# Loading ten weight matrices whole into three staging places instead of in thirty pieces into five

### Which function is being tuned?

```python
# L0, for l in range(2)
m_left  = einsum('bsh,oh->bso', h, W_left[l])
m_right = einsum('bsh,oh->bso', h, W_right[l])
u_left, u_right = einsum('bih,bjh->bij', h, m_left) / temper, einsum('bih,bjh->bij', h, m_right) / temper
u = u_left * adj_tri + u_left * diag_mask + u_right * swapaxes(adj_tri, 1, 2)
delta_exp_u = exp(u) * adj
attention = delta_exp_u / (sum(delta_exp_u, axis=2, keepdims=True) + 1e-10)
h_lin = einsum('bsh,oh->bso', h, W_lin[l]) + b_lin[l]
h = relu(layer_norm(matmul(attention, h_lin), ln_a[l], ln_b[l]))
# L1, 12 heads
q, k, v = x @ Wq.T, x @ Wk.T, x @ Wv.T + bv
p = softmax(q k^T * scale + 2 adj), rows of zeros left out
out = (p v) @ Wo.T + bo
# whole
h = maximum(layernorm(x), 0); x = x + L0(h, adj)
h = maximum(layernorm(x), 0); x = x + L1(h, adj)
```

### What does the change do?

The host lays out each weight as 128 rows of 3x384 floats, so that one transfer brings a whole weight, 576 KB, with 4.5 KB contiguous for each partition. There are three places for them: a new tile weight_room, the front of prob_t and the front of prob. Weight k goes to place k modulo 3, and from the fourth on its load waits until the weight before it in that place is split (by threes of piece_lo). A split of a piece now waits for the whole weight. The eight vectors lie in one tile and come in one transfer with 12 KB for each partition. The order of the splits on ScalarE and VectorE is unchanged, as is the order of the other loads; the size reserved by dynamic_dma_scratch_size is set to 1024.

```diff
         w_hi = {k: sb(f"w_hi_{k}", [P, KC, H], F32R) for k in WEIGHTS}
         w_lo = {k: sb(f"w_lo_{k}", [P, KC, H], F32R) for k in WEIGHTS}
-        ln_a = [sb(f"ln_a{l}", [P, H]) for l in range(LAYERS)]
-        ln_b = [sb(f"ln_b{l}", [P, H]) for l in range(LAYERS)]
-        b_lin = [sb(f"b_lin{l}", [P, H]) for l in range(LAYERS)]
-        b_v = sb("b_v", [P, H])
-        b_o = sb("b_o", [P, H])
+        vecs = sb("vecs", [P, VECTORS, H])
+        b_lin, ln_a, ln_b = ([vecs[:, 2 * i + l, :] for l in range(LAYERS)] for i in range(3))
+        b_v, b_o = vecs[:, 6, :], vecs[:, 7, :]
...
         pieces = [(k, c) for k in WEIGHTS for c in range(KC)]
-        stages = [prob_t[:, :, :, :].rearrange("p a b c -> p (a b c)")[:, i * H:(i + 1) * H] for i in range(5)]
-        piece_loaded = [ctx.enter_context(nc.semaphore(f"piece_loaded{i}")) for i in range(len(stages))]
+
+        room = [sb("weight_room", [P, KC * H])[:, :],
+                prob_t[:, :, :, :].rearrange("p a b c -> p (a b c)")[:, 0:KC * H],
+                prob[:, :, :, :].rearrange("p a b c -> p (a b c)")[:, 0:KC * H]]
+        weight_loaded = [ctx.enter_context(nc.semaphore(f"weight_loaded{i}")) for i in range(len(room))]
+
+        def stage(i):
+
+            k, c = divmod(i, KC)
+            slot = k % len(room)
+            return room[slot][:, c * H:(c + 1) * H], weight_loaded[slot], 16 * (k // len(room) + 1)
+
...
-            def load_piece(i):
-                if i >= len(stages):
-                    sp.wait_ge(piece_lo, i - len(stages) + 1)
-                k, c = pieces[i]
-                sp.dma_start(stages[i % len(stages)], w[WEIGHTS.index(k), c * P:(c + 1) * P, :])\
-                    .then_inc(piece_loaded[i % len(stages)], 16)
+            def load_weight(k):
+                if k >= len(room):
+                    sp.wait_ge(piece_lo, KC * (k - len(room) + 1))
+                sp.dma_start(room[k % len(room)], w[k]).then_inc(weight_loaded[k % len(room)], 16)
 
...
             load_x(0)
-            for i in range(3 * KC):
-                load_piece(i)
-            for i, t in enumerate([b_lin[0], b_lin[1], ln_a[0], ln_a[1], ln_b[0], ln_b[1], b_v, b_o]):
-                sp.dma_start(t[:, :], vec[i:i + 1, :].to_broadcast([P, H])).then_inc(vec_loaded, 16)
+            for k in range(3):
+                load_weight(k)
+            sp.dma_start(vecs[:, :, :].rearrange("p i h -> p (i h)"), vec[0:1, :].to_broadcast([P, VECTORS * H]))\
+                .then_inc(vec_loaded, 16)
             load_adj_n(0)
             load_adj_tr(0)
             load_residual(0)
             load_x(1)
-            for i in range(3 * KC, len(pieces)):
-                load_piece(i)
+            for k in range(3, len(WEIGHTS)):
+                load_weight(k)
...
             def split_piece(i):
                 k, c = pieces[i]
-                act.wait_ge(piece_loaded[i % len(stages)], 16 * (i // len(stages) + 1))
-                act.activation(w_hi[k][:, c, :], stages[i % len(stages)], ACT.Copy).then_inc(piece_hi, 1)
+                src, loaded, value = stage(i)
+                act.wait_ge(loaded, value)
+                act.activation(w_hi[k][:, c, :], src, ACT.Copy).then_inc(piece_hi, 1)
 
...
             def split_piece(i):
                 k, c = pieces[i]
+                src = stage(i)[0]
                 dve.wait_ge(piece_hi, i + 1)
-                dve.tensor_tensor(w_lo[k][:, c, :], stages[i % len(stages)], w_hi[k][:, c, :].bitcast(F32),
+                dve.tensor_tensor(w_lo[k][:, c, :], src, w_hi[k][:, c, :].bitcast(F32),
                                   ALU.subtract).then_inc(piece_lo, 1)
 
             def split_later_piece(i):
                 k, c = pieces[i]
-                dve.wait_ge(piece_loaded[i % len(stages)], 16 * (i // len(stages) + 1))
-                dve.tensor_copy(w_hi[k][:, c, :], stages[i % len(stages)]).then_inc(piece_hi, 1)
+                src, loaded, value = stage(i)
+                dve.wait_ge(loaded, value)
+                dve.tensor_copy(w_hi[k][:, c, :], src).then_inc(piece_hi, 1)
                 split_piece(i)
 
...
-                            dve.wait_ge(vec_loaded, 16 * VECTORS)
+                            dve.wait_ge(vec_loaded, 16)
                         dve.wait_ge(gnn_full[l].sem, gnn_full[l].at(g, tile_index("H", s) + 1))
-                        dve.tensor_tensor(h_lin[:, s, 0:H], banks[BANK[step]][:, 0:H], b_lin[l][:, :], ALU.add)\
+                        dve.tensor_tensor(h_lin[:, s, 0:H], banks[BANK[step]][:, 0:H], b_lin[l], ALU.add)\
                             .then_inc(gnn_free[l].sem, 1)
...
-        "in_x": a["x"], "in_adj": adj, "in_adj_t": adj_t, "in_w": np.stack([w[k] for k in WEIGHTS]),
+        "in_x": a["x"], "in_adj": adj, "in_adj_t": adj_t, "in_w": np.stack([w[k].reshape(KC, P, H).transpose(1, 0, 2).reshape(P, KC * H) for k in WEIGHTS]),
         "in_vec": np.concatenate([a["L0_gnn_b_lin"], a["L0_gnn_ln_a"], a["L0_gnn_ln_b"],
-                                  a["L1_gnn_bv"][None], a["L1_gnn_bo"][None]]),
+                                  a["L1_gnn_bv"][None], a["L1_gnn_bo"][None]]).reshape(1, -1),
     }
     arrays = {k: np.ascontiguousarray(t) for k, t in arrays.items()}
-    nc = bacc.Bacc("TRN2", target_bir_lowering=False, num_devices=1)
+    nc = bacc.Bacc("TRN2", target_bir_lowering=False, num_devices=1, dynamic_dma_scratch_size=1024)
     args = [nc.dram_tensor(k, t.shape, mybir.dt.from_np(t.dtype), kind="ExternalInput").ap() for k, t in arrays.items()]
     args.append(nc.dram_tensor("out", (GRAPHS, NODES, H), F32, kind="ExternalOutput").ap())
     build(nc, *args)
```

More of the change, by code:

```diff
@@ L416, in iteration @@
                         if isinstance(g, int) and g == 0:
-                            pool.wait_ge(vec_loaded, 16 * VECTORS)
+                            pool.wait_ge(vec_loaded, 16)
                         if out_stored.due(g, 0):
@@ L421, in iteration @@
                         for s in range(NB):
-                            pool.tensor_tensor(acc[:, s, :], x1[:, s, :], b_o[:, :], ALU.add)\
+                            pool.tensor_tensor(acc[:, s, :], x1[:, s, :], b_o, ALU.add)\
                                 .then_inc(acc_ready.sem, 1)
@@ L589, in gnn_norm_stats @@
                 dve.scalar_tensor_tensor(out=z[:, s, :], in0=tile[:, 0:H], scalar=mean_var[:, s, 0:1],
-                                         in1=ln_a[l][:, :], op0=ALU.subtract, op1=ALU.mult)\
+                                         in1=ln_a[l], op0=ALU.subtract, op1=ALU.mult)\
                     .then_inc(gnn_free[l].sem, 1)
@@ L602, in gnn_norm_finish @@
                 fin = dve.scalar_tensor_tensor(out=z[:, s, :], in0=z[:, s, :], scalar=rstd[:, s:s + 1],
-                                               in1=ln_b[l][:, :], op0=ALU.mult, op1=ALU.add)
+                                               in1=ln_b[l], op0=ALU.mult, op1=ALU.add)
                 if l < LAYERS - 1:
@@ L689, in iteration @@
                         dve.wait_ge(proj_full.sem, proj_full.at(g, PROJ[step] + 1))
-                        dve.tensor_tensor(v[:, s, :], banks[BANK[step]][:, 0:H], b_v[:, :], ALU.add)\
+                        dve.tensor_tensor(v[:, s, :], banks[BANK[step]][:, 0:H], b_v, ALU.add)\
                             .then_inc(proj_free.sem, 1)
```

### What does the profiler show before the change?

One profiled execution on the slowest core, in us unless ns is written; L12 is line 12 of the kernel. 1 busy time (PEld: TensorE's weight loads), 2 busy tenths in 40 slices (PEclk: granted clock), 3 DMA queues, 4 the chain that ended last, 5 costly groups with the idle time before them and its releaser, 6 DMA issues.

```text
span 1906.7 us, 46635 instructions
## 1 busy us (share of the span) xinstructions
PE 1836.7 (96%) x13568; PEld 1674.3 (88%) x13568; DVE 1621.5 (85%) x5334; ACT 1245.7 (65%) x3495; POOL 335.6 (18%) x585
## 2 busy tenths in 40 slices
PE   3799999999999999999999999999999999999976
PEld 3788999999999999998999899999999999999865
DVE  5788888988888988889888888898888898888865
ACT  1157667667666767766767766766766676776666
POOL 1121112111112211111211111211111221111110
PEclk9899999999999999999999999999999999999987
DMA  5177555567655557655557755556765555764554
GB/s 172 40 101 108 80 78 86 88 99 107 86 87 75 90 92 107 96 81 78 90 84 107 107 78 77 86 88 99 107 86 87 75 90 92 107 96 74 79 76 61
DMA packets 149892, 171.51 MB, mean 90 GB/s; under 512 B 9825, under 2 KB 137569, under 8 KB 149857
## 3 DMA queue, kind: packets, MB, share of 16 engines
q1 hardware_dynamic: 149856, 171.09, 58.4%
HBM read 57.80 MB, written 12.58 MB: 37 GB/s over the span
## 4 chain that ended last, share of the span: by engine, by line
PE 94%; DMA 2%; DVE 2%; ACT 1%; issue 1%; SPq 0%; POOL 0%; DVEq 0%; ACTq 0%; POOLq 0%
PE ps_bank L765 63%; PE ps_bank L884 9%; PE ps_bank L841 9%; PE ps_bank L896 5%; PE ps_bank L874 5%; PE ps_bank L806 2%; DMA qk_stack<-qk_parts 1%; PE ps_bank L848 1%; DMA prob_t<-in_w 1%; SPq L329 0%; ACT prob L507 0%; ACT prob L516 0%; ACT prob_t L527 0%; DVE w_lo_left L553 0%; DVE stats L581 0%
## 5 line engine op out<-in xcount | busy, mean ns | idle before, releaser
L507 ACT ACTIVATE prob<-neg_t,neg_max 128x256 f32<-128x256 f32 x768 | 382.6, 502 | 72.0 <-DVE neg_max L709 48.9
L516 ACT ACTIVATE prob<-prob,row_scale 128x256 f32<-128x256 f32 x768 | 343.8, 502 | 74.0 <-DVE row_scale L730 74.0
L709 DVE CUSTOM_DVE_ANT_0 neg_t<-ps_bank,adj_c 128x256 f32<-128x256 f32 x768 | 290.0, 417 | 66.0 <-PE ps_bank L874 63.6
L475 ACT ACTIVATE g_hi<-ps_bank 128x512 fp32r<-128x512 f32 x192 | 115.0, 599 | 266.2 <-PE ps_bank L765 266.2
L527 ACT ACTIVATE prob_t<-ps_bank 128x512 f32<-128x512 f32 x384 | 228.3, 595 | 75.5 <-PE ps_bank L884 73.3
L717 DVE TENSOR_REDUCE any_t<-neg_t 128x2 f32<-128x512 f32 x384 | 254.8, 677 | 1.2
L884 PE MATMUL ps_bank<-ident,prob 128*128 128x128 f32 x1536 | 235.7, 277 | 9.2 <-ACT prob L516 7.0
L884 PEld LDWEIGHTS ps_bank<-ident,prob 128*128 128x128 f32 x1536 | 182.8, 142 | 39.2 <-issue 27.1
L841 PE MATMUL ps_bank<-h_lin,att 128*128 128x385 f32 x512 | 187.8, 500 | 5.3 <-POOL att L429 5.3
L765 PE MATMUL ps_bank<-hT_hi,w_hi_left 128*128 128x256 f32 x576 | 176.6, 307 | 16.1 <-DVE hT_lo L574 16.1
L874 PE MATMUL ps_bank<-qk_stack 128*128 128x256 f32 x768 | 160.9, 298 | 4.1 <-DMA qk_stack<-qk_parts 4.1
(11 more groups left out here) (118 smaller groups left out, 5247.0 us busy)
## 6 DMA issues: line engine op xcount, KB each, us to landing
qk_stack<-qk_parts SPq DMA_DIRECT2D x384, 256.0 KB, 7.0
x_in<-in_x SPq DMA_DIRECT2D x32, 384.0 KB, 3.8
x<-in_x SPq DMA_DIRECT2D x32, 384.0 KB, 8.4
out<-acc SPq DMA_DIRECT2D x32, 384.0 KB, 3.9
adj_n<-in_adj SPq DMA_DIRECT2D x32, 256.0 KB, 2.9
adj_tr<-in_adj_t SPq DMA_DIRECT2D x32, 256.0 KB, 2.7
adj_c<-in_adj SPq DMA_DIRECT2D x32, 256.0 KB, 8.2
prob_t<-in_w SPq DMA_DIRECT2D x30, 192.0 KB, 2.5
```

The lines of the kernel that those rows point to most:

```text
L475: act.activation(g_hi[:, c, :], banks[BANK[step]][:, :], ACT.Copy).then_inc(gnn_hi[l].sem, 1)
L507: ins = act.activation(prob[:, k % PROB_BUFS, i, :], neg_t[:, k % 2, i, :], ACT.Exp, bias=neg_max[:, col:col + 1], scale=-1.0, accum_out=r ...
L516: ins = act.activation(prob[:, k % PROB_BUFS, i, :], prob[:, k % PROB_BUFS, i, :], ACT.Copy, scale=row_scale[:, col:col + 1])
L709: ins = dve.tensor_tensor_reduce(neg_t[:, k % 2, i, :], banks[BANK[step]][:, i * NODES:(i + 1) * NODES], adj_c[:, qb, :], -2.0, BIG, ALU.a ...
```

### How long did it take before?

| | |
|---|---|
| median of 3 runs | 1909.39 us (1908.49 to 1910.62) |
| profiled execution, its own time | 1908.53 us |
| its span in the profile | 1906.7 us |
| TensorE matmul busy | 1836.7 us (96%) |
| VectorE busy | 1621.5 us (85%) |
| ScalarE busy | 1245.7 us (65%) |
| GpSimd busy | 335.6 us (18%) |
| chain that ended last, share of TensorE / DMA / VectorE | 94% / 2% / 2% |
| weight transfers | 30 of 192 KB, median 2.5 us to landing |

### Faster or slower?

The edit hardly moved the run time (-0.15%).

The changed kernel takes 1904.56 us (median of 20 runs) against 1907.39 us for the kernel before (20 runs): ratio 0.9985, 95% interval 0.9978 to 0.9991, 2.8 us less by the medians. In the profiled executions the span falls from 1906.7 to 1904.0 us, and busy times hardly move (VectorE 1621.5 and 1621.6 us): work has not become cheaper, a wait near the start has become shorter.

The account below looks back on a forecast made before the run. The prediction took the steady loop as bound by TensorE and unchanged, with the gain in the first 60 us: 1909.4 - 4.6 (earlier landing of the fourth weight) = 1904.8 us, range 1901.6 to 1908.4 us.

Parts of the forecast that it names:

- Where the gain is: First 60 us, not the steady loop: VectorE's 7.82 us wait for the fourth weight's first piece is the most to gain.
- undiminished: From the fourth weight's landing to the kernel's end: the whole 4.6 us of earlier landing was expected to reach the end.
- What sets the landing: Start of the kernel: 5.64 MB from about 2.2 us at 350 GB/s take 16.1 us, landing at 18.3 us.
- Waiting for whole weights costs at most 1 to 2 us and disappears in the wait that is left: ScalarE and VectorE, first and second weight: waiting for each whole costs at most 1 to 2 us, hidden in VectorE's remaining wait.
- The strongest rival: Start: near 300 GB/s, 6.23 MB need 20.8 us, landing about 23 us, time 1909.2 us; within 0.2% had chance 0.36.

### Why was the prediction right, and which of its steps was not?

**Main cause.** The change makes the kernel 2.8 us faster (ratio 0.9985, 0.9978 to 0.9991) because the transfers at the start are issued without waiting for stages. The DMA engines, which from 6 to 12 us had been 67% and 79% busy, stay full, and move 4.63 instead of 3.40 MB by 15 us. So the fourth weight lands at 19.25 instead of 22.95 us, and VectorE, which stands still until then with everything later behind it, waits 3.42 instead of 7.82 us. With nothing but nine stages in place of five in the kernel before (and the change's value of dynamic_dma_scratch_size), the fourth weight landed at 19.32 us and the kernel took 0.9981 of the time (0.9972 to 0.9990). With one wait put back in the changed kernel, ahead of its third weight, the engines fell to 69 GB/s from 6 to 9 us, the landing went to 21.68 us and the ratio to 0.9997 (0.9988 to 1.0006).

**Where the gain is: right, but not undiminished.** The forecast was that only the start counts, that VectorE's 7.82 us of waiting for the first piece of the fourth weight is the most that can be had, and that what comes earlier there reaches the end undiminished. The wait shrank, the landing came 3.70 us earlier (4.6 us forecast), and TensorE's first product with a weight starts 3.70 us earlier (24.46 instead of 28.16 us). The store of the first result (`out<-acc`) is issued at 168.57 instead of 171.50 us, 2.93 us earlier. From it to the 29th store every kernel tried here takes 1585.13 to 1585.15 us, so a lead at the first store is kept to the 29th: the loop neither adds nor takes.

What follows the 29th store, the drain, is not the same in all traces, though no edit here touches its part of the program. One trace of each kernel, against the one of before:

| kernel | landing earlier by, us | first store earlier by, us | from the 29th store to the end, us |
|---|---|---|---|
| before | | | 150.05 |
| the change | 3.70 | 2.93 | 150.28 |
| the change, fourth weight ahead of graph 1's input | 5.31 | 3.95 | 147.91 |
| the change, weights in 1.5 KB runs | 2.82 | 2.98 | 150.13 |
| the change, eight vector transfers | 3.62 | 2.71 | 147.78 |
| before, one vector transfer | 1.51 | 2.55 | 147.01 |
| before, nine stages | 3.63 | 1.53 | 147.58 |
| the change, third weight held back | 1.27 | 1.51 | 150.06 |

The short drains have a mean granted clock of 0.90 and the long ones of 0.87 or 0.88 (1.00 is 2.4 GHz), for the same 850 matmuls. Runs of one kernel differ likewise: of the 20 runs of the changed kernel one took 1901.1 us at a mean granted clock of 0.992 and one 1906.8 us at 0.984. So spans of single traces, 2.5 us apart by the drain alone, cannot rank these kernels; the ratios of many runs can, within about 0.0009 either way. Nor does the landing set the lead alone. With nine stages 2.71 us were left when the input of graph 2 was issued (60.35 instead of 63.06 us) and 1.57 us at that of graph 3 (111.61 instead of 113.18 us); between them, from 100 to 110 us, the granted clock reads 0.83 there and 1.00 before. Whether that belongs to the kernel or to the one execution is not known, so that nine stages bring the whole gain in time rests on the times of their 11 runs and not on the trace.

**How near the number came: luck.** 1904.8 us was forecast and 1904.56 us measured. But the forecast took 4.6 us off 1909.39 us, the median of three runs, and over 20 runs the kernel before takes 1907.39 us: the gain was 2.8 us, and a starting point 2.0 us too high made up for a gain 1.8 us too large.

**What sets the landing: the step that failed.** The forecast divided 5.64 MB by the full rate, estimated at 350 GB/s, from 2.2 us on, and took it that the fourth weight would follow in the queue as soon as the engines got to it. The rate was better than that (389 and 400 GB/s from 3 to 9 us). But the transfer was issued at 15.02 us, later than before (14.50), because the input of graph 1 stands ahead of it and waits for TensorE's transposes of graph 0; the engines then had gaps (shares of 0.89 and 0.79 from 12 to 18 us). Before, that wait cost nothing, as SyncE reached it only at 13.8 us. With the fourth weight issued ahead of that load, at 7.75 us, the engines stayed full, the landing was 17.64 us and the time 0.9975 of before (0.9966 to 0.9984): only then does a sum over bytes, which had given 18.3 us with that load counted in, come near the kernel. An estimate that was too low for the rate and a wait that was not seen partly cancelled.

**"Waiting for whole weights costs at most 1 to 2 us and disappears in the wait that is left": not settled.** In the changed kernel's trace the second weight's split ends later, graph 0's statistics start at 10.00 instead of 9.29 us, and the transposes follow. As they release the input of graph 1 and with it the fourth weight, these 0.7 us stay on the path there. But they need not come from whole weights: with the eight vector transfers put back the statistics start at 9.40 us, and with the fourth weight moved ahead at 9.05 us, both with whole weights too. Between traces whose transfers up to that point are the same this moment differs by about 1 us.

**The strongest rival, a rate near 300 GB/s with the fifth weight sharing the engines, which leaves no gain: did not come about.** The rate was higher. The sharing did happen: the fifth and sixth weights were issued at 15.53 and 16.01 us, before the fourth had landed. Thirty pieces in nine stages ran at 299 to 346 GB/s from 3 to 15 us, and the landing was still 19.32 us, as VectorE needed only the first 192 KB of the fourth weight.

**The parts that showed no gain of their own.** With the longer runs the rate was higher (389 and 400 against 354 and 387 GB/s in the same stretches with 1.5 KB runs, one trace each), but the time was the same with either, 0.9985 and 0.9986. One transfer for the vectors gave nothing beside the rest (eight again: 0.9983), and 0.9990 by itself on the kernel before, where SyncE came to the later loads 3.2 us earlier for it. A difference of under 2 us between two of these kernels would hardly show in the ratios.

The Trainium skill, "DMA: Bandwidth & Descriptors", section "Anatomy of one DMA — SWDGE (gpsimd) path", says that the DMA engines do not wait on semaphores, and that a wait happens on the issuing sequencer before dispatch. That section is about transfers issued by GpSimd; the traces agree for those issued by SyncE: one wait there, put back ahead of the third weight, left the engines with 69 GB/s. The same page's "Rules for kernel authors" advise to issue a DMA early and to wait on its semaphore late; nine stages let SyncE issue the pieces early (out by 5.6 instead of 8.3 us) with nothing else merged, and the landing was that of the whole change.

### What carries over to other kernels?

When a first use waits for a transfer, read two rows before blaming its size: when it was issued, and whether the engines were full until it landed. Gaps in the DMA share while transfers are still to come point to the program order of the issuing engine, and more places to land can then bring the landing forward as much as larger transfers do. Once the issues are early, look for the next wait in that same order, since every transfer behind it is held too. And before crediting a change at the start with a difference of two spans, see how much of it is there when the loop begins: the drain of two traces can differ by as much.

### What did the hardware show beside this?

Part of the earlier start is paid back on TensorE, for a while. The first 54 products of graph 0 on the chain, before and after (start us, duration us). The chain before:

```profile
28.16 7.99 PE ps_bank L765 x54
```

The chain after:

```profile
24.46 8.53 PE ps_bank L774 x54
```

The difference of 0.54 us is mostly matmuls that take 0.41 us instead of 0.28: before until about 31.3 us, 3.1 us after the first, and after until about 28.7 us, 4.2 us after the first. TensorE had been idle since its transposes, 14.4 us before and 10.0 us after. The granted clock reads 1.00 in these stretches of both traces, so this column does not tell why. It is read from two traces alone and was not tried by itself. It is also not what is missing at the end: the four products that follow (L841 before, L850 after) take 2.50 us after and 2.92 before, and VectorE's next step behind them starts at 44.44 instead of 48.03 us, 3.6 us earlier again.

At a DMA share near 1 the rate was not one number: from 3 to 6 us 299 GB/s with pieces of 192 KB, 354 GB/s with whole weights in 1.5 KB runs, and 389 GB/s with 4.5 KB runs. A stretch mixes transfers, so these are not rates of one kind of transfer. In the Trainium skill the page "DMA: Bandwidth & Descriptors", section "Specifications", gives about 358 GB/s as the limit of HBM for one core; here, with one core at work, 3 us stretches that hold only loads of weights and inputs reach 407 GB/s (the change, 18 to 21 us) and 416 GB/s (fourth weight ahead, 15 to 18 us).
